# Layer 0's attention as a rotation of single tiles, with the softmax in two halves of heads

## The edit

The pairs become a rotation of single tiles. In round n, for n from -2 to 9, the engines go through up to four tiles: e = n+2 (entering: normalisation, projections, rope), a = n+1 (scores, softmax, values), b = n (sum with x, second normalisation, cross-attention) and c = n-1 (third normalisation, router logits).

- Scores, maximum, subtraction, exponential, row sums and multiplication run in two halves of eight heads, each with its own semaphore count.
- The copy of the statistics (`seen`) is gone. GpSimd also computes -mean * rstd, and ScalarE applies the normalisation as one activation with scale and bias; it was a VectorE operation.
- GpSimd adds the two parts of rope. ScalarE copies both halves of the turned probabilities; VectorE had one of them.
- The sum with the attention goes into `X` in place (before: `xt`).
- k is turned into bank 2, not bank 1.
- The loads get semaphores of their own, `x` is loaded in two parts, and the masks are set up behind tile 0's statistics. Context tiles are loaded and regions cleared by single tiles.

Core of the diff:

```diff
+        def tiles(n):
+            return [t if 0 <= t < TILES else None for t in (n + 2, n + 1, n, n - 1)]
...
-            sp.dma_start(X[:], x).then_inc(loaded, 16)
-            sp.dma_start(W[:], w_attn).then_inc(loaded, 16)
+            sp.dma_start(X[:, 0:2], x[:, 0:2]).then_inc(x_loaded[0], 16)
+            sp.dma_start(W[:], w_attn).then_inc(w_loaded, 16)
+            sp.dma_start(X[:, 2:TILES], x[:, 2:TILES]).then_inc(x_loaded[1], 16)
...
+            for n in SPAN:                                   # GpSimd
+                e_, a_, b_, c_ = tiles(n)
+                probabilities(b_, 1)
+                add_rope(a_)
+                rsqrt(c_, 2)
+                rsqrt(e_, 0)
+                rsqrt(b_, 1)
+                probabilities(a_, 0)
...
-                nc.vector.tensor_copy(seen[k][s][:], stats[k][s][:])
...
-            dve.wait_ge(loaded, 16 * (4 + B2))
...
+            for n in SPAN:                                   # VectorE
+                e_, a_, b_, c_ = tiles(n)
+                take(e_)
+                if e_ == 0:
+                    set_masks()
+                add_attention(b_)
+                shift(a_, 0)
+                shift(a_, 1)
+                row_sums(a_, 0)
+                row_sums(a_, 1)
+                rope(e_)
+                x_shift(b_)
+                low_part(c_)
+                x_probs(b_)
+                place_k(e_, 0)
+                place_k(e_, 1)
+                add_read_out(b_)
...
+            def apply_norm(t, k):                            # ScalarE
...
+                nc.scalar.activation(to, X[:, t, :], ACT.Identity, bias=shift_by[k][s][:], scale=rstd[k][s][:]).then_inc(xn_ready[k], 1)
...
+            for n in SPAN:                                   # ScalarE
+                e_, a_, b_, c_ = tiles(n)
+                keep_pT(b_, 0)
+                keep_pT(b_, 1)
+                keep_qT(a_)
+                x_keep_pT(c_)
+                keep_aT(b_)
+                apply_norm(c_, 2)
+                apply_norm(e_, 0)
+                apply_norm(b_, 1)
+                keep_xT(c_, 2)
+                exps(a_, 0)
+                keep_xT(e_, 0)
+                exps(a_, 1)
+                keep_xT(b_, 1)
+                high_part(c_)
+                keep_logits(c_)
+                place_v(e_)
+                x_exps(b_)
...
+            for n in SPAN:                                   # TensorE
+                e_, a_, b_, c_ = tiles(n)
+                score(a_, 0)
+                score(a_, 1)
+                turn_xn(c_, 2)
+                turn_xn(e_, 0)
+                turn_xn(b_, 1)
+                route(c_)
+                project(e_)
+                x_score(b_)
+                turn_probs(a_, 0)
+                turn_probs(a_, 1)
+                turn_qk(e_)
+                x_turn_probs(b_)
+                weigh_values(a_)
+                x_read_out(b_)
+                project_out(a_)
```

More of the change, by code:

```diff
@@ L261, in attention0 @@
         rstd = [slots(f"rstd{k}", [P, 1]) for k in range(3)]
-        xt = [slots(f"xt{n}", [P, D]) for n in range(2)]
+        shift_by = [slots(f"shift_by{k}", [P, 1]) for k in range(3)]
         xn = slots("xn", [P, D])
@@ L282, in attention0 @@
         xPT = slots("xPT", [P, P])
-        loaded = sem("loaded")
+        k_loaded = sem("k_loaded")
+        x_loaded = [sem(f"x_loaded{h}") for h in range(2)]
+        w_loaded = sem("w_loaded")
+        mask_loaded = sem("mask_loaded")
         ctx_loaded = [sem(f"ctx_loaded{s}") for s in range(2)]
-        set_up = sem("set_up")
+        causal_set = sem("causal_set")
+        masks_set = sem("masks_set")
+        pool_step = sem("pool_step")
+        x_added = sem("x_added")
+        rope_parts = sem("rope_parts")
         bufs_set = sem("bufs_set")
@@ L374, in _ @@
                 clear_region(r)
[L375 to L380, removed]
+            for t in range(2, TILES):
+                sp.wait_ge(read_out, t - 1)
+                load_ctx(t)
+                for r in range(2 * t, 2 * t + 2):
                     clear_region(r)
@@ L395, in _ @@
             pool.wait_ge(bufs_set, 1)
[L397 to L419, removed]
+            step = Steps(pool, pool_step, 0)
@@ new lines, in _, with rsqrt @@
+            step.start(0)
+            def rsqrt(t, k):
+                if t is None:
+                    return
+                s = t % 2
+                pool.wait_ge(var_ready[k], t + 1)
+                step.done(nc.gpsimd.tensor_tensor(rstd[k][s][:], veps[k][s][:], half[:, 0:1], ALU.pow))
+                step.wait()
+                nc.gpsimd.tensor_scalar(shift_by[k][s][:], mv[k][s][:, 0:1], rstd[k][s][:], -1.0, ALU.mult, ALU.mult
+                                        ).then_inc(rstd_ready[k], 1)
@@ new lines, in add_rope, with probabilities @@
+            def add_rope(t):
+                if t is None:
+                    return
+                s = t % 2
+                pool.wait_ge(rope_parts, t + 1)
+                nc.gpsimd.tensor_tensor(qk[s][:], qk[s][:], rot[s][:], ALU.add).then_inc(rope_ready, 1)
+            def probabilities(t, c):
+                if t is None:
+                    return
+                s, part = t % 2, slice(c * CH, (c + 1) * CH)
+                pool.wait_ge(rs_ready, t * C + c + 1)
+                nc.gpsimd.tensor_tensor(e[s][:, part], e[s][:, part], bc(rs[s][:, part], 2, SEQ), ALU.mult).then_inc(probs_ready, 1)
@@ L427, in _ @@
[L427 to L435, removed]
@@ L436, in _, with set_masks @@
-            dve.wait_ge(set_up, 1)
-            def normalise(i, s, k, x):
-                step.done(nc.vector.bn_stats(stats[k][s][:], x))
+            step = Steps(dve, dve_step, 0)
+            step.start(0)
+            def set_masks():
+                nc.vector.tensor_copy(idb[:], ident)
+                nc.vector.tensor_copy(causal[:], K[:, K_CAUSAL:K_CAUSAL + SEQ]).then_inc(causal_set, 1)
+                dve.wait_ge(mask_loaded, 16 * (1 + B2))
+                nc.vector.memset(maskf[:], 0.0).then_inc(maskf_set, 1)
+                dve.wait_ge(maskf_set, 1)
+                for b in range(B2):
+                    rows = slice(b * SEQ, (b + 1) * SEQ)
+                    nc.vector.tensor_copy(maskf[rows, :, rows], mask8[rows]).then_inc(maskf_set, 1)
+                nc.vector.tensor_copy(upper[:], KR[:, R_UP:R_UP + P])
+                dve.wait_ge(maskf_set, 1 + B2)
+                nc.vector.tensor_scalar(maskneg[:], maskf[:], 1.0, -NEG, ALU.subtract, ALU.mult).then_inc(masks_set, 1)
@@ L444, in normalise, with take, rope @@
                 nc.vector.tensor_scalar(veps[k][s][:], mv[k][s][:, 1:2], EPS, None, ALU.add).then_inc(var_ready[k], 1)
[L446 to L451, removed]
+            def take(t):
+                if t is None:
+                    return
+                if t == 0:
+                    dve.wait_ge(k_loaded, 16)
+                    dve.wait_ge(x_loaded[0], 16)
+                if t == 2:
+                    dve.wait_ge(x_loaded[1], 16)
+                normalise(t, 0)
+            def rope(t):
+                if t is None:
+                    return
+                s = t % 2
+                dve.wait_ge(qk_ready, t + 1)
                 q3 = bank(s, 1).rearrange("p (h d) -> p h d", d=HD)
@@ L484, in keep_pT @@
[L484 to L496, removed]
+                nc.vector.tensor_tensor(r4, q4[:, :, :, ::-1], sin, ALU.mult).then_inc(rope_parts, 1)
@@ new lines, in place_k, with shift @@
+            def place_k(t, c):
+                if t is None:
+                    return
+                s = t % 2
+                dve.wait_ge(kT_turned, t + 1)
+                kT = bank(s, 2)[:, 0:2 * P].rearrange("p (c b k) -> p c b k", c=C, b=B2)
+                nc.vector.tensor_tensor(
+                    Kbd[s][:, c].rearrange("p b (h k) -> p b h k", h=CH), bc(kT[:, c], 2, CH),
+                    bc(bc(K[:, K_H16:K_H16 + CH], 1, B2), 3, SEQ), ALU.mult).then_inc(k_placed, 1)
+            def shift(t, c):
+                if t is None:
+                    return
+                s, part = t % 2, slice(c * CH, (c + 1) * CH)
+                dve.wait_ge(scored, t * C + c + 1)
+                sc = bank(s, 1 + c).rearrange("p (h k) -> p h k", k=SEQ)
+                step.done(nc.vector.tensor_reduce(mx[s][:, part], sc, AX, ALU.max))
+                step.wait()
+                nc.vector.tensor_tensor(e[s][:, part], sc, bc(mx[s][:, part], 2, SEQ), ALU.subtract).then_inc(shifted, 1)
@@ new lines, in row_sums, with add_attention @@
+            def row_sums(t, c):
+                if t is None:
+                    return
+                s, part = t % 2, slice(c * CH, (c + 1) * CH)
+                dve.wait_ge(exp_ready, t * C + c + 1)
+                step.done(nc.vector.tensor_reduce(rs[s][:, part], e[s][:, part], AX, ALU.add))
+                step.wait()
+                nc.vector.reciprocal(rs[s][:, part], rs[s][:, part]).then_inc(rs_ready, 1)
+            def add_attention(t):
```

(185 more changed lines are left out.)

226 lines of the change are left out of this document (72 added, 154 removed).

## The program it belongs to

```python
# layer 0, 16 heads of 16 features, causal
x = x + attn(layernorm(x))             # q, k, v = projections; q, k = rope(q, k)
                                       # probs = softmax(q k^T / 4 + causal); (probs v) Wo
# cross-attention: one head over the batch's own context, masked
h = layernorm(x)
x = x + softmax(where(mask, h ctx^T / 16, -1e30)) ctx
# feed-forward: 8 experts, 2 of them for each token, and 2 shared ones
h = layernorm(x)
logits = h w_router^T
```

## Where the time went without the edit

| | |
|---|---|
| time, median of 3 | 1017.29 us (1015.28 to 1020.36) |
| profiled execution | 1021.07 us, span 1019.3 us |
| busy over the span | PE 77%, PEld 48%, DVE 56%, ACT 32%, POOL 24% |
| mean granted TensorE clock | 0.872 |
| instructions | 13,200 |

### Its profile

How to read it: one execution, slowest core, us unless ns; L and a number is a source line. 1 busy time by engine, 2 the same in 40 slices (tenths; PEclk the granted TensorE clock), 3 DMA queues, 4 the chain that set the end, 5 groups by cost and what they waited for, 6 DMA issues and landing times. The chain is left out here.

```text
span 1019.3 us, 13200 instructions
## 1 busy us (share of the span) xinstructions
PE 779.9 (77%) x4289; PEld 488.0 (48%) x4291; DVE 574.4 (56%) x1365; ACT 326.8 (32%) x741; POOL 247.1 (24%) x294
## 2 busy tenths in 40 slices
PE   2666676389999989899527588898898717999990
PEld 1334353268866655565303355555555404655550
DVE  2677867634422211222464899999997453554454
ACT  0223222134323211222133466656665402222220
POOL 1112111060000000000354333444543321333332
PEclk9877787579999998999755799999999758999995
DMA  9240514054405795776301000111104108999946
GB/s 342 90 172 36 206 39 169 0 192 180 170 6 192 289 355 211 271 268 235 94 20 53 1 22 7 39 34 33 45 27 151 47 23 288 316 336 321 325 136 221
DMA packets 52691, 151.90 MB, mean 149 GB/s; under 512 B 6705, under 2 KB 36273, under 8 KB 47377
## 3 DMA queue, kind: packets, MB, share of 16 engines
q1 hardware_dynamic: 47296, 135.99, 37.3%
q0 software_dynamic: 5328, 15.08, 4.0%
HBM read 109.87 MB, written 41.17 MB: 148 GB/s over the span
## 5 line engine op out<-in xcount | busy, mean ns | idle before, releaser
L1161 PE MATMUL ps<-f_rw,f_xT 128*128 128x512 f32 (+1 forms) x276 | 116.3, 546 | 15.0 <-DMA f_rw<-w_routed 14.4
L1082 DVE TENSOR_TENSOR f_rh<-f_gate,ps 128x256 f32<-128x256 f32 (+1 forms) x69 | 26.0, 377 | 142.4 <-ACT f_gate L1020 83.7
L1975 ACT ACTIVATE b_PX<-ps 128x512 f32<-128x512 f32 x128 | 72.9, 597 | 43.5 <-PE ps L2200 41.4
L1703 DVE TENSOR_REDUCE b_smax<-ps 128x4 f32<-128x1024 f32 x64 | 77.8, 1216 | 12.9 <-PE ps L2176 12.9
L1161 PEld LDWEIGHTS ps<-f_rw,f_xT 128*128 128x128 f32 x276 | 52.6, 196 | 48.9 <-issue 24.9
L2430 POOL DMA_INDIRECT y<-f_ys,f_to x47 | 45.2, 962 | 110.0 <-DVE f_ys L2479 106.5
L1020 ACT ACTIVATE f_gate<-ps 128x256 f32<-128x256 f32 (+1 forms) x69 | 24.1, 349 | 143.1 <-PE ps L1161 142.7
L1453 POOL MEMSET b_half<- 128x1 f32 x1 | 0.1, 101 | 267.7 <-POOLq L64 267.7
L2200 PE MATMUL ps<-b_Q,b_Cx 100*128 100x256 f32 x256 | 55.3, 320 | 10.2 <-ACT b_PX L1975 6.9
L1182 PE MATMUL ps<-f_rw,f_rhT 128*128 128x256 f32 x230 | 61.8, 385 | 0.4 <-DVE f_ys L1066 0.4
L2176 PE MATMUL ps<-b_Cx,b_Q 96*128 96x512 f32 x128 | 47.5, 455 | 15.8 <-DVE b_smax L1703 9.8
(11 more groups left out here) (321 smaller groups left out, 1765.0 us busy)
## 6 DMA issues: line engine op xcount, KB each, us to landing
f_rw<-w_routed SPq DMA_DIRECT2D x23, 1920.0 KB, 8.0
rows<-a_blank SPq DMA_DIRECT2D x16, 1152.0 KB
rw<-w_ffn SPq DMA_DIRECT2D x24, 704.0 KB
f_rw<-w_ffn SPq DMA_DIRECT2D x23, 704.0 KB
f_xs<-rows SPq DMA_DIRECT2D x47, 144.0 KB
f_yk<-y SPq DMA_DIRECT2D x8, 512.0 KB, 6.8
f_raw<-w_shared SPq DMA_DIRECT2D x10, 384.0 KB
b_Cx<-ctx_parts SPq DMA_DIRECT2D x96, 32.0 KB
```

Of the source, the lines that this page charges most:

```text
L1082: nc.vector.tensor_tensor(rh[u % 2][:, 0:n], gate[u % 2][:, 0:n], ps[:, u % 4, n:2 * n], ALU.mult).then_inc(r_h, 1)
L1161: mm = nc.tensor.matmul(ps[:, u % 4, 0:2 * n], xT[b % 2][:, c, :], rw[b % R_SLOTS][:, off:off + 2 * n], start=(c == 0), stop=(c == C - 1))
L1703: nc.vector.tensor_reduce(smax[t % 2][:, k // C, k % C, :], ps[:, FIRST:FIRST + 2, :].rearrange("p u (g n) -> p (u g) n", g=2), AX, ALU.ma ...
L1975: nc.scalar.activation(PX[g % RING][:].rearrange("p c m -> p (c m)"), ps[:, RETS + G_TURN[g] % 2, :], ACT.Exp, scale=XSC).then_inc(turn_re ...
```

## Measured

Run time went down by 4.8%.

The changed kernel takes 970.06 us (median of 10, 967.87 to 979.3) where the kernel before takes 1020.39 us on the same chip (median of 10). The ratio is 0.9521, 95% interval 0.9483 to 0.9559: 4.8% faster, about 49 us. The forecast was 994 us, 980 to 1007: the direction was right, the gain twice the 23 us of the forecast and outside the range.

The account below looks back on a forecast made before the run. In layer 0's attention no engine is full; each engine's fixed order sets the time, TensorE and its handshakes the new round. Rounds 20 us plus head 8 less ends 5 give 23 us off: 994 us, range 980 to 1007.

Parts of the forecast that it names:

- the round of 17 to 19 us, set by TensorE: Layer 0's attention: one walked round of the new kernel takes 17 to 19 us, set by TensorE and its handshakes.
- gets nothing off: Layer 0's attention: the change takes no work from TensorE, which is busy 14 us a tile.
- The sum over the rounds: Layer 0's attention: some seven rounds, each 3 us shorter, take about 20 us off.
- the half-empty first round and the last tile's chain: Ends of layer 0's attention: these, the chain being about 29 us, give back about 5 us of the gain.
- the first score near 32 us: Kernel before, layer 0's attention: the first score is ready for its shift near 32 us.
- VectorE's load: Layer 0's attention: moving copies, rope's addition and normalisations off VectorE leaves it 13 us a tile, from 15 to 16.
- The head: Start of layer 0's attention: tile 0's rope can begin near 15 instead of 23.70 us, 8 us earlier.
- The other side: Layer 0's rounds: GpSimd's and ScalarE's added work chains up to over 24 us a round, kernel near 1035 us; slower 0.04.

## Afterwards

### Why the prediction was wrong

The direction was right: 994 us (980 to 1007) was forecast, a gain of 23 us, and the kernel took 970.06, a gain of 49 us. The main cause of the gain is that single tiles in four roles fill the waits in which the pairs of tiles left every engine. In the kernel before a pair took 41.3 us with VectorE busy 30.7 and TensorE 27.7; after, a tile takes 13.63 us with VectorE busy 12.24 and TensorE 12.09. The middle of the stage, from the first row maximum of the first tiles to that of the last, shrank from 126.65 to 95.24 us. With the rotation, its halves of heads and its separate loads, but all of VectorE's old work left on VectorE, the kernel already reached 0.9651 of the time before; the full change reached 0.9521.

At the same full clock and with all of VectorE's old work in both, two tiles took 37.97 us in pairs (with filler matmuls in TensorE's waits) and 29.28 us in the rotation (two rounds of 14.64). Of these 8.7 us, 6.4 are VectorE's waits that went. The other 2.3 are VectorE's busy time, nearly all of it in one operation, the low part (what the rounded copy of a turned tile leaves out): it took 1.54 us in pairs beside GpSimd's multiplication and 0.41 in the rotation, where it stands elsewhere.

**The step that failed: the round of 17 to 19 us, set by TensorE.** The forecast followed TensorE and its hand-overs through one round of the new kernel, one after the other, and got 17 to 19 us where the kernel before needs 21 a tile. The round measured 13.63 us.

- The durations were too long. The forecast took TensorE's 14 us of busy time a tile from the kernel before and said that TensorE "gets nothing off". These durations belong to a granted clock of 0.76 to 0.80. With the waits filled the clock is 1.00 in most rounds, and the same matmuls are busy 12.09 us. The kernel before with 42 filler matmuls in a pair's waits ran its pairs at a clock of 1.00 and took 0.9824 of the time, 18 us less. The clock is an effect of the schedule, and the forecast held it fixed. By TensorE's busy time (13.9 and 12.09 us a tile) that is an estimated 1.8 of the 4.4 us between 18 and 13.63.
- The rest is overlap that the forecast put in a row. In the trace the round is a loop of two parts. From rope to VectorE's last statistics it is VectorE's for 8.9 us, and the placement of k (2.36 us of that) runs beside TensorE's weighing of values, read-out and output projection. Then 4.8 us go through GpSimd, ScalarE and TensorE's projection back to rope, with VectorE's softmax work beside them. One more VectorE operation of 0.91 us in the first part made the round 14.65 us; a projection that took 1.7 us longer at the lower clock made it 15.30. So neither engine sets the round alone: both are on the loop, VectorE with most of it.

**The sum over the rounds** does not follow from the forecast's own round either. It took 3 us off in each of seven rounds, 20 us. But the middle of the kernel before is three pairs, six tiles at 21.1 us, and the new one has seven rounds: at 18 us a round it would have lasted 126 us, as long as before. Only because the round was 13.6 us did the middle give 31.4 us. The 5 us that the forecast gave back for the half-empty first round and the last tile's chain do not cover that extra round. The ends themselves gave nothing back: the first round took 12.78 us, and the tail from the last group's first maximum to the clamp 26.28, forecast at 29 and 31.12 before. The forecast also put the first score near 32 us, where the kernel before has it at 34.01; this changed little.

**VectorE's load.** The forecast left VectorE 13 us a tile; its own terms, 15.4 less 3.1, give 12.3, and 12.24 was measured. That this fits so well is in part luck. Start to start, the moved operations cost less than their durations: the copy of the statistics lasts 0.17 us and delays the next operation by 0.08. The low part, which the forecast did not count, made up for it by taking 0.68 us instead of 1.54. What the load is worth depends on the schedule. The same work taken off VectorE in the pairs gave a ratio of 1.0002; in the rotation it made the difference between 0.9651 and 0.9521, about 13 us. Of these, 7.6 lie in the rounds and 5.5 in the head, where a normalisation on VectorE stands behind the set-up of the masks.

**The head.** Rope of tile 0 was forecast near 15 us and began at 15.34, where it was 23.70: right. The first maximum comes 10.9 us earlier; from rope to it there are 7.7 us instead of 10.3, with one tile and not two ahead of it. With the first loads waited for together again, rope began at 23.90 us and the kernel took 977.81 us, 0.9602 of the kernel before.

**The halves**, which the forecast did not size: with the softmax whole the round took 14.65 us and the kernel 0.9594 of the time before, so they are worth 0.7% of it.

**The other side** of the forecast, GpSimd and ScalarE chaining up to a round of over 24 us, did not come. Both got dearer work, GpSimd's rope addition 1,271 ns for VectorE's 692 and ScalarE's normalisation 600 for 405, but they are busy 5.7 and 7.2 us of a round of 13.63 and have room. The Trainium skill, "GPSIMD Engine Reference", in "4.1 Engine selection", puts two-input elementwise work on GpSimd at about twice VectorE's time; the trace agrees with 1.8 times.

The shares do not add up one by one, since they were measured as single steps from different kernels: the clock in the pairs 18 us, the moved work in the rotation 13, the loads 8, the halves 7 to 8. What the rotation alone, without loads and halves, is worth was not run; nor was a kernel in pairs with both the fillers and the lighter VectorE.

### What to carry to other kernels

Moving work off an engine pays only where that engine's own order sets the time. Look for the longest idle stretches first: here the same 3 us a tile were worth nothing while each pair waited for its hand-overs, and 7.6 us over seven rounds once the waits were filled. When a change fills TensorE's waits, take its matmuls at the full clock. Size the new round by the loop that comes back to its own start, counting once what runs side by side; the busiest engine's work is a bound from below (12.24 us of 13.63 here). Idle time of an engine on that loop is no reserve if it is a wait for something that the engine itself starts. Count the rounds of both kernels over the same stretch before multiplying a saving by them. And add up VectorE's short operations from start to start, not by their durations.

### What the runs showed of the hardware

**Work that nobody reads can make a kernel faster.** Bf16 matmuls of 128x512 in the waits of the pairs, 42 in each full one, took the granted clock from 0.79 to 1.00 and 1.8% off the time.

**A round can lose the clock with no long wait in it.** In the round of 15.30 us the longest wait of TensorE ahead of the slow stretch was 0.64 us. TensorE's timeline of the changed kernel:

```profile
49.91 0.44 PE L731 MATMUL ps<-K,a_xn 128*128 128x128 f32 x2 [0.16 <-ACT a_xn L616]
50.99 0.44 PE L731 MATMUL ps<-K,a_xn 128*128 128x128 f32 x2 [0.64 <-ACT a_xn L616]
51.26 0.59 PE L847 MATMUL ps<-a_W,a_xT 128*128 128x8 f32 x4
52.04 3.66 PE L742 MATMUL ps<-a_W,a_xT 128*128 128x512 f32 x4 [0.18 <-ACT a_xT L627]
```

and the stretches around it:

```profile
50.00:52.00 2.00, 1.22 (x8) 0.84 (x8) 1.97 (x4) 1.66 (x5) 0.26 (x1) 1.00 0.97 410
52.00:54.00 2.00, 1.96 (x3) 0.93 (x4) 1.51 (x4) 1.25 (x4) 1.13 (x2) 0.55 0.73 299
54.00:56.00 2.00, 2.00 (x8) 0.50 (x9) 0.27 (x1) 0.00 (x0) 0.91 (x1) 0.60 0.00 0
56.00:58.00 2.00, 2.00 (x25) 1.83 (x22) 1.54 (x5) 0.73 (x2) 0.90 (x1) 1.00 0.00 0
```

The clock is 1.00 to 52 us, near the 1.2 GHz level (0.5) to 56, and 1.00 again. The four projection matmuls take 3.66 us, where the same four take 1.98 at 94.61 us, at the full clock. The later rounds have the same order and the same waits ahead of the projection (0.16, 0.63 and 0.18 us at 92.49 to 94.61 us), and keep the clock. Each such spell costs 1.6 to 1.7 us of a round (15.30 for 13.63, 16.23 and 16.35 for 14.65). What decides between the two is left open.

**A VectorE operation is longer beside one of GpSimd.** The low part, a VectorE operation on two SBUF tensors, has three durations. In the pairs of the kernel before, where GpSimd multiplies the probabilities at the same time, two of them take 3.08 us; in the same kernel's tail, with GpSimd idle, one takes 0.42:

```profile
83.91 3.08 DVE L520 TENSOR_TENSOR xl<-a_xT,xh 128x256 fp32r<-128x256 f32 x2
...
190.07 0.42 DVE L520 TENSOR_TENSOR xl<-a_xT,xh 128x256 fp32r<-128x256 f32 x1 [0.77 <-ACT xh L637]
```

In the changed kernel it starts while GpSimd adds rope, and takes 0.68 us; with that addition on VectorE it took 0.41:

```profile
98.00 1.27 POOL L423 TENSOR_TENSOR a_qk<-a_qk,a_rot 128x512 f32<-128x512 f32 x1 [0.52 <-DVE a_rot L489]
...
98.88 0.68 DVE L563 TENSOR_TENSOR xl<-a_xT,xh 128x256 fp32r<-128x256 f32 x1
```

The Trainium skill, "GPSIMD Engine Reference", in "1. Specifications", names SBUF interfaces that the two share, with contention for VectorE instructions of two SBUF inputs; the trace fits it.
